# Query bias folded into the projection weights, the keys' constant folded into a column, three partial sums instead of four

## The edit

Four edits. (1) When `Wq` is staged, its first row is broadcast to all partitions and subtracted from every row but the first; the first row becomes the query bias, and the first feature of the normalized input is set to the constant 4 (the input's scale). The projection then includes the bias: the two evictions on ScalarE and the one on VectorE take no bias column, and each takes both heads (128x512) at once instead of one head (128x256) at a time. The shift is made on VectorE for the first quarter and on GpSimd for the other three. (2) The key tile gets a 129th column that holds a constant; ScalarE's squared sum includes it and writes straight to the argument of the norm, so VectorE's scale-and-add is left out and GpSimd waits for ScalarE. (3) Three partial sums instead of four, taken in turn; all are read back after all experts' products, in the order 2, 0, 1. (4) The sums are read, added and stored in eight pieces instead of four.

```diff
-NACC = 4
+NACC = 3
-ACC_OF = [(e + 1) % 3 for e in range(21)] + [1, 2, 3, 1, 2, 3, 1, 2, 3, 2, 3]
+ACC_OF = [e % 3 for e in range(32)]
+READ_ORDER = (2, 0, 1)
...
-                sp.dma_start(stage_q[:, :, n], Wq.rearrange("(c p) n -> p c n", p=P)[:, :, n]).then_inc(ld_q[g], 16)
+                sp.dma_start(first_row[:, 1, n], Wq[0, n].partition_broadcast(P)).then_inc(ld_row0[g], 16)
+                sp.dma_start(stage_q[0:1, 0, n], bq[n].rearrange("(o n) -> o n", o=1)).then_inc(ld_q[g], 16)
+                sp.dma_start(stage_q[1:P, 0, n], Wq[1:P, n]).then_inc(ld_q[g], 16)
+                sp.dma_start(stage_q[:, 1, n], Wq[P:2 * P, n]).then_inc(ld_q[g], 16)
...
-            sp.dma_start(prow[0:NH, :], bq.rearrange("(h d) -> h d", d=HD)).then_inc(ld_rows, 16)
...
+            sp.wait_ge(shifted_0, 1)
+            sp.wait_ge(shifted, NKV - 1)
             load_experts(STAGED, RESIDENT - STAGED, ld_w)
...
-            for n in range(NACC):
-
-                sp.wait_ge(y_done, -(-(n + 1) * B * H // EW))
+            sp.wait_ge(y_done, -(-NACC * B * H // EW))
+            for n in READ_ORDER:
+
                 sp.wait_ge(added[n], 16 * ACC_OF.count(n))
...
-                        high_part(ld_q[g], 16, wq_h[:, :, q_cols(g)], stage_q[:, :, q_cols(g)])
+                        high_part(shifted if g else shifted_0, max(g, 1), wq_h[:, :, q_cols(g)], stage_q[:, :, q_cols(g)])
...
-                    act_e.activation(k_sq[:, :], kv_sb[rw % 2][:, 0:HD], ACT.Square,
-                                     accum_out=ssk[:, :]).then_inc(ssk_ready, 1)
+                    act_e.activation(k_sq[:, :], kv_sb[rw % 2][:, 0, :], ACT.Square, scale=RK_MUL**0.5,
+                                     accum_out=norm_arg[:, NF - 1:NF]).then_inc(ssk_ready, 1)
...
-                    for n in range(2):
-                        h = gw * HPG + bw * 2 + n
-                        ins = act_e.activation(qT_h[:, h, :], q_ps[rw % 2][:, n * GT:(n + 1) * GT], ACT.Identity,
-                                               bias=bq_s[:, h:h + 1])
+                    act_e.copy(qT_h[:, h0:h0 + 2, :].rearrange("p h t -> p (h t)"), q_ps[rw % 2][:, :])
                     wait(act_e, sumsq_done, W)
-                    for n in range(2):
-                        h = gw * HPG + bw * 2 + n
-                        ins = act_e.activation(q_sq[:, n, :, :].rearrange("p b t -> p (b t)"),
-                                               q_ps[rw % 2][:, n * GT:(n + 1) * GT], ACT.Square, bias=bq_s[:, h:h + 1])
-                    ins.then_inc(q_squared, 1)
+                    act_e.activation(q_sq[:, :, :, :].rearrange("p n b t -> p (n b t)"), q_ps[rw % 2][:, :],
+                                     ACT.Square).then_inc(q_squared, 1)
...
+            dve.memset(xn[:, :, 0:1], X_SCALE)
+
+            def shift_first():
+
+                dve.wait_ge(consts, 1)
+                dve.tensor_scalar(not_first[:, :], ident[:, 0:1], -1.0, 1.0, ALU.mult, ALU.add).then_inc(row0_step, 1)
+                dve.wait_ge(row0_step, 1)
+                dve.wait_ge(ld_row0[0], 16)
+                dve.tensor_scalar(first_row[:, 0, q_cols(0)], first_row[:, 1, q_cols(0)], not_first[:, 0:1], None,
+                                  ALU.mult).then_inc(row0_step, 1)
+                dve.wait_ge(row0_step, 2)
+                dve.wait_ge(ld_q[0], 48)
+                dve.tensor_tensor(stage_q[:, :, q_cols(0)], stage_q[:, :, q_cols(0)], first_row[:, :, q_cols(0)],
+                                  ALU.subtract).then_inc(shifted_0, 1)
...
-                if has(U + AHEAD_K, NU):
-                    dve.wait_ge(ssk_ready, U + AHEAD_K + 1)
-                    dve.tensor_scalar(norm_arg[:, NF - 1:NF], ssk[:, :], RK_MUL, RK_ADD, ALU.mult, ALU.add).then_inc(rk_arg, 1)
...
-                    for n in range(2):
-                        h = gw * HPG + bw * 2 + n
-                        ins = dve.scalar_tensor_tensor(qT_l[:, h, :], q_ps[rw % 2][:, n * GT:(n + 1) * GT], bq_s[:, h:h + 1],
-                                                       qT_h[:, h, :], ALU.add, ALU.subtract)
-                    ins.then_inc(q_split, 1)
+                    h0 = gw * HPG + bw * 2
+                    dve.tensor_tensor(qT_l[:, h0:h0 + 2, :].rearrange("p h t -> p (h t)"), q_ps[rw % 2][:, :],
+                                      qT_h[:, h0:h0 + 2, :].rearrange("p h t -> p (h t)"), ALU.subtract).then_inc(q_split, 1)
...
+            def shift(g):
+                pool.wait_ge(row0_step, 1)
+                pool.wait_ge(ld_row0[g], 16)
+                pool.tensor_scalar(first_row[:, 0, q_cols(g)], first_row[:, 1, q_cols(g)], not_first[:, 0:1], 1.0,
+                                   ALU.mult, ALU.mult).then_inc(row0_later, 1)
+                pool.wait_ge(row0_later, g)
+                pool.wait_ge(ld_q[g], 48)
+                pool.tensor_tensor(stage_q[:, :, q_cols(g)], stage_q[:, :, q_cols(g)], first_row[:, :, q_cols(g)],
+                                   ALU.subtract).then_inc(shifted, 1)
+
             def slot(i, r, has):
                 U = i * UPG + r
+                if isinstance(i, int) and U + UPG in (1, 2, 3):
+                    shift(U + UPG)
                 if has(U + AHEAD_K, NU) or has(U + AHEAD_K - 1, NU):
 
+                    if has(U + AHEAD_K - 1, NU):
+                        pool.wait_ge(rq_arg, U + AHEAD_K)
                     if has(U + AHEAD_K, NU):
-                        pool.wait_ge(rk_arg, U + AHEAD_K + 1)
-                    else:
-                        pool.wait_ge(rq_arg, U + AHEAD_K)
+                        pool.wait_ge(ssk_ready, U + AHEAD_K + 1)
```

More of the change, by code:

```diff
@@ L50 @@
 RK_MUL, RK_ADD = RK_C2 / (HD * Q_SCALE**2), RK_C2 * RMS_EPS
+RK_EPS_COLUMN = (RK_ADD / RK_MUL)**0.5
 AHEAD_S, AHEAD_K, AHEAD_Q = 2, 5, 6
@@ L97, in xattn_moe_program @@
         STAGED = -(-(QW + OW + KVW) // EW)
+        first_row = arena[:, STAGED * EW:STAGED * EW + QW].rearrange("p (c n) -> p c n", c=C)
         wo_h, wo_l = sb("wo_h", [P, NH, H], F16), sb("wo_l", [P, NH, H], F16)
@@ L110, in xattn_moe_program @@
         q_sq = sb("q_sq", [P, 2, GS, P])
-        kv_sb = [sb(f"kv_sb{n}", [P, 2 * HD]) for n in range(2)]
-        k_sq = sb("k_sq", [P, HD])
+        kv_sb = [sb(f"kv_sb{n}", [P, 2, HD + 1]) for n in range(2)]
+        k_sq = sb("k_sq", [P, HD + 1])
         kn = [sb(f"kn{n}", [P, HD]) for n in range(2)]
-        ssk = sb("ssk", [P, 1])
         NF = GS * 2 + 1
@@ L143, in xattn_moe_program @@
         empty_row = sb("empty_row", [P, ROW])
-        prow = sb("prow", [NH + 2, P])
+        prow = sb("prow", [2, P])
         wcls_sb = sb("wcls_sb", [NE, H])
         cols = sb("cols", [P, 160])
-        bq_s, kqw = sb("bq_s", [P, NH]), sb("kqw", [P, 1])
+        kqw, not_first = sb("kqw", [P, 1]), sb("not_first", [P, 1])
         wclsT = cols[:, 32:160].rearrange("p (c n) -> p c n", c=C)
@@ L171, in xattn_moe_program @@
         ld_w, ld_wl, ld_xe = sem("ld_w"), sem("ld_wl"), [sem(f"ld_xe{n}") for n in range(NXE)]
-        ld_acc = [[sem(f"ld_acc{n}_{c}") for c in range(4)] for n in range(NACC)]
+        ld_acc = [[sem(f"ld_acc{n}_{c}") for c in range(8)] for n in range(NACC)]
         table_clear, sums_clear, x2_stored, rows_out = sem("table_clear"), sem("sums_clear"), sem("x2_stored"), sem("rows_out")
@@ L178, in xattn_moe_program @@
         const_step, consts, w_high, w_low = sem("const_step"), sem("consts"), sem("w_high"), sem("w_low")
+        ld_row0, row0_step, row0_later = [sem(f"ld_row0_{g}") for g in range(NKV)], sem("row0_step"), sem("row0_later")
+        shifted_0, shifted = sem("shifted_0"), sem("shifted")
         cols_ps, cols_sb, cols_ready = sem("cols_ps"), sem("cols_sb"), sem("cols_ready")
@@ L186, in xattn_moe_program @@
             sem(n) for n in ("q_done", "q_squared", "q_split", "sumsq_done", "rq_arg"))
-        kv_done, kv_copied, ssk_ready, rk_arg, norm_ready, kn_ready, vh_ready, v_split = (
-            sem(n) for n in ("kv_done", "kv_copied", "ssk_ready", "rk_arg", "norm_ready", "kn_ready", "vh_ready", "v_split"))
+        kv_done, kv_copied, ssk_ready, norm_ready, kn_ready, vh_ready, v_split = (
+            sem(n) for n in ("kv_done", "kv_copied", "ssk_ready", "norm_ready", "kn_ready", "vh_ready", "v_split"))
         kT_done, kTh_ready, kT_split = sem("kT_done"), sem("kTh_ready"), sem("kT_split")
@@ L252, in xattn_moe_program @@
         out_v = out.rearrange("b s d -> s b d")
-        CH = 4
+        CH = 8
         sums = [arena[:, n * B * H:(n + 1) * B * H].rearrange("p (t d) -> p t d", d=H) for n in range(NACC)]
@@ L276, in _ @@
                 sp.dma_start(kv_c[:, c, :, 1, :], Wv[rows, :].rearrange("p (g d) -> p g d", d=HD)).then_inc(ld_kv, 16)
-            sp.dma_start(prow[0:NH, :], bq.rearrange("(h d) -> h d", d=HD)).then_inc(ld_rows, 16)
-            sp.dma_start(prow[NH:NH + 1, :], qn_w.rearrange("(o d) -> o d", o=1)).then_inc(ld_rows, 16)
-            sp.dma_start(prow[NH + 1:NH + 2, :], kn_w.rearrange("(o d) -> o d", o=1)).then_inc(ld_rows, 16)
```

(55 more changed lines are left out.)

## The program it belongs to

```python
q = layernorm(x) @ Wq + bq            # 16 heads of 128
k, v = ctx @ Wk + bk, ctx @ Wv + bv   # 4 heads of 128
q, k = rmsnorm(q, qn_w), rmsnorm(k, kn_w)
x = x + softmax(q @ k.T / sqrt(128) + mask) @ v @ Wo
h = layernorm(x)
ids, w = top8(softmax(h @ w_cls.T) + bias)
x = x + sum over chosen experts e < 32 of w_e * (silu(g) * u) @ w_down[e],  (g, u) = split(h @ w_gate_up[e])
```

## Where the time went without the edit

| quantity | value |
|---|---|
| median of 3 runs | 597.92 us (596.05 to 598.63) |
| profiled execution, its span | 601.76 us, 599.3 us |
| TensorE products, weight loads, busy | 481.6 us (80%), 408.9 us (68%) |
| VectorE, ScalarE, GpSimd busy | 443.8 us (74%), 382.9 us (64%), 361.4 us (60%) |
| chain that ended last: TensorE, VectorE, GpSimd, issue, ScalarE, DMA | 21%, 20%, 17%, 15%, 12%, 12% of the span |
| 0 to 25 us: DMA share | 0.82 |
| 50 to 465 us: TensorE, VectorE, ScalarE, GpSimd busy | 388.0, 366.7, 331.5, 276.4 us of 415 |
| 550 to 600 us: DMA share, VectorE busy | 0.86, 22.1 us |

### Profiler output for the unedited kernel

One profiled execution on the slowest core, in us unless ns is written; L12 is line 12 of the kernel. 1 busy time (PEld: TensorE's weight loads), 2 busy tenths in 40 slices (PEclk: granted clock), 3 DMA queues, 4 the chain that ended last, 5 costly groups with the idle time before them and its releaser, 6 DMA issues.

```text
span 599.3 us, 13231 instructions
## 1 busy us (share of the span) xinstructions
PE 481.6 (80%) x4203; PEld 408.9 (68%) x4203; DVE 443.8 (74%) x1451; ACT 382.9 (64%) x1348; POOL 361.4 (60%) x385
## 2 busy tenths in 40 slices
PE   3689999999999999999999999999863008888600
PEld 2577888898898898789789878988642006666400
DVE  3678989989989988998998899799773202444336
ACT  3589888887888788798878879888631002333100
POOL 1244444444887679488768948867847671777520
PEclk9799999999999999999999999999986557999955
DMA  7900999100520150042010001002600003788889
GB/s 184 300 21 7 311 334 353 45 2 1 191 85 2 60 172 1 0 157 76 0 60 24 1 0 45 7 1 69 190 1 30 6 7 87 133 137 144 206 229 364
DMA packets 57583, 60.57 MB, mean 101 GB/s; under 512 B 7954, under 2 KB 52921, under 8 KB 57540
## 3 DMA queue, kind: packets, MB, share of 16 engines
q1 hardware_dynamic: 46788, 53.69, 28.5%
q0 software_dynamic: 10752, 6.35, 7.2%
HBM read 37.94 MB, written 38.88 MB: 128 GB/s over the span
## 4 chain that ended last, share of the span: by engine, by line
PE 21%; DVE 20%; POOL 17%; issue 15%; ACT 12%; DMA 12%; SPq 2%; DVEq 0%; POOLq 0%; ACTq 0%
POOL expert_rows L1019 11%; PE bank L371 11%; DMA token_sums<-q_parts 8%; ACT prob L635 6%; PE bank L477 4%; DVE prob L914 4%; POOL prob L1057 3%; PE bank L515 3%; POOL norm L1031 3%; DVE nb L923 2%; DVE oT_l L890 2%; DMA q_parts<-expert_rows 2%; DVE arena L988 1%; DVE pT_l L884 1%; DMA arena<-L_xattn_Wq 1%
## 5 line engine op out<-in xcount | busy, mean ns | idle before, releaser
L1019 POOL DMA_INDIRECT expert_rows<-sendbuf,slot_idx x112 | 113.3, 1012 | 37.0 <-issue 27.9
L635 ACT ACTIVATE prob<-prob,nb 128x128 f32<-128x128 f32 x256 | 99.5, 393 | 29.6 <-DVE nb L923 29.5
L1057 POOL TENSOR_TENSOR prob<-prob,rps 128x512 f32<-128x512 f32 x64 | 69.1, 1080 | 71.5 <-DVE rps L952 71.0
L1031 POOL TENSOR_TENSOR norm<-norm_arg,mhalf 128x5 f32<-128x5 f32 x65 | 77.1, 1185 | 44.7 <-DVE norm_arg L899 44.3
L371 PE MATMUL bank<-xT_h,arena 128*128 128x256 f16 x512 | 97.4, 278 | 0.5 <-DVE xT_l L748 0.4
L477 PE MATMUL bank<-wo_h,oT_h 128*128 128x256 f16 x256 | 70.3, 275 | 10.4 <-DVE oT_l L890 10.1
L515 PEld LDWEIGHTS bank<-ones,q_sq 128*128 128x128 f32 x512 | 67.6, 194 | 11.9 <-ACT q_sq L619 3.4
L1075 POOL DMA_INDIRECT token_sums<-q_parts x32 | 49.5, 1547 | 37.2 <-DVE q_parts L976 17.9
L914 DVE SCALAR_TENSOR_TENSOR prob<-bank,norm,mask_sb 128x128 f32<-128x128 f32 x256 | 71.4, 340 | 0.0
L371 PE MATMUL bank<-xT_l,arena 128*128 128x256 f16 x256 | 71.2, 278 | 0.0
L477 PE MATMUL bank<-wo_h,oT_l 128*128 128x256 f16 x256 | 70.1, 274 | 0.0
(11 more groups left out here) (146 smaller groups left out, 1320.9 us busy)
## 6 DMA issues: line engine op xcount, KB each, us to landing
arena<-token_sums SPq DMA_DIRECT2D x16, 512.0 KB, 6.5
token_sums<-zeros SPq DMA_DIRECT2D x3, 2048.0 KB, 8.0
expert_rows<-empty_row SPq DMA_DIRECT2D x1, 4624.0 KB, 20.0
q_parts<-expert_rows SPq DMA_DIRECT2D x32, 144.5 KB, 2.6
arena<-L_ffn_w_gate_up SPq DMA_DIRECT2D x2, 1792.0 KB, 15.4
arena<-L_ffn_w_gate_up SPq DMA_DIRECT2D x2, 1280.0 KB, 19.5
xg<-x SPq DMA_DIRECT2D x8, 256.0 KB, 3.4
cg<-ctx SPq DMA_DIRECT2D x8, 256.0 KB, 2.9
```

The costliest lines, as they stand in the source:

```text
L635: ins = act_e.activation(p_h, p_h, ACT.Exp, bias=nb[r % 2][:, h:h + 1], accum_out=psm[r % 2][:, h:h + 1])
L1019: pool.indirect_dma_start(out=table, out_offset=bass.IndirectOffsetOnAxis(ap=idx[:, bb, k:k + 1], axis=0), in_=rows[:, bb, :], in_offset=N ...
L1031: pool.tensor_tensor(norm[:, (r + AHEAD_K - 1) % UPG, :], norm_arg[:, :], mhalf[:, :], ALU.pow).then_inc(norm_ready, 1)
L1057: pool.tensor_tensor(prob[k][:, :, :], prob[k][:, :, :], rps[k][:, :].rearrange("p (h o) -> p h o", o=1).to_broadcast([P, HPG, P]), ALU.mu ...
```

## On the chip

The edit cost 5.7% of the run time.

The changed kernel takes 631.85 us (631.47 to 634.79, 4 runs) against 598.27 us before (596.05 to 601.28, 4 runs), a ratio of 1.0568, 95% interval 1.0512 to 1.0625: slower by 34 us.

The account below looks back on a forecast made before the run. The prediction took the long middle stretch to be held by a chain passing between TensorE (21%), VectorE (20%), GpSimd (17%) and ScalarE (12%). It summed 597.9 - 8 + 5 - 7 = 588 us, range 578 to 598.

Parts of the forecast that it names:

- The middle stretch, 8 us gained: Between first and last output correction: merged VectorE and ScalarE instructions save 11 us, counted as 8 as TensorE or GpSimd binds sooner.
- 6% off either engine's busy time: Middle stretch: merged instructions save about 6% of VectorE's or ScalarE's busy time; on their third of the chain, 11 us.
- The start, 5 us lost: Before the first norms: 1 MB of broadcast rows and GpSimd's shift, about 3 us a group, lose 5 us.
- 6.94 us: Start of the kernel before: ScalarE was said to wait already 6.94 us for the query weights.
- The tail, 7 us gained by adding first and reading after: End of kernel: three sums read after undisturbed scatter-adds, 2 MB less read, nearly all reading late; 7 us gained.
- The strongest way to the other side, 605 us: Middle stays bound by TensorE and GpSimd, start loses 10 us, late reads cancel the tail's gain: 605 us; slower given 0.09.

## Review

### Why the prediction was wrong

The main cause is the shape of a transfer. To put the bias in the place of the first weight row, each quarter's load was cut so that one transfer has 127 rows, and it ran on one of the sixteen DMA engines: the DMA share was 0.06 to 0.07 at 25 to 26 GB/s, its rows of 2 KB followed one another every 0.08 us, and the quarters came 11.7 and 12.3 us apart. With nothing but these transfers put into the kernel before it took 636.4 instead of 599.4 us. With the 127 rows cut into 15 and 112 the changed kernel took 599.6 us, and with 14 and 113 it took 629.3 us.

- **The middle stretch, 8 us gained: right in kind, too large.** It gained 5.0 us (397.2 to 392.2 us from the first output correction to the last). The merged instructions cost what was priced (0.580 and 0.676 us against 0.579 and 0.685), but of the 28.3 us that ScalarE saved, 15.3 stand as a longer wait for GpSimd's norm, which is not faster (1.19 us each, before and after). The prediction took 6% off either engine's busy time; over the whole span VectorE's fell by 3.5% (443.8 to 428.3 us) and ScalarE's by 7.5% (382.9 to 354.0). What each merged instruction gave was not tried alone.
- **The start, 5 us lost: the step that failed.** The prediction counted 1 MB of broadcast rows and about 3 us of GpSimd a quarter. The start lost 40.8 us (first output correction at 92.4 instead of 51.6 us). It priced the bytes and the new arithmetic and never looked at the new row counts of the transfers that carry the old bytes; these cost 32.2 us, the difference that cutting them into 15 and 112 made to the start. It also read 6.94 us as ScalarE's wait for query weights; that is a transfer from issue to landing, and ScalarE waited 5.2 us for it.
- **Shift and broadcast by themselves were undersized too.** With the transfers mended the start still lost 8.6 us, and without broadcast and shift the kernel took 590.6 us with the start of before. GpSimd's part was sized well (2.34 and 0.69 us a quarter), but three quarters follow one another there ahead of the first norm, which came at 30.65 us instead of 21.67. By the prediction's own 3 us three of them make 9, where it counted 5 for the whole start.
- **The tail, 7 us gained by adding first and reading after: right, slightly large.** It gained 5.3 us. First to last addition took 11.2 us less, all of it in the last four, where reads had run beside them (landings of 6.6 to 9.8 us instead of 3.7 to 4.5), and reading late gave back 6.3 us. The trace shows the two together; no run took them apart.
- **The strongest way to the other side, 605 us,** doubled the start's loss and cancelled the gains, which by its own terms adds up to 608 us. It pointed at the right stretch, but with the price of the same mechanism, so it stayed 27 us short.

The sum by measured terms is +40.8 - 5.0 - 5.3 = +30.5 us, the difference of the profiled spans (599.3 to 629.8 us). With the transfers mended it is +8.6 - 5.3 - 4.9 = -1.6 us, and that kernel's time ratio was 0.9996 (0.9970 to 1.0022): what is left of the change pays in the middle and the tail just what its shift costs at the start. Both gains came again in the four variants of the changed kernel: 391.9 to 393.9 us for the middle and 144.6 to 146.6 for the tail, against 397.2 to 397.9 and 150.5 to 150.8 in the two runs of the kernel before.

### What to carry to other kernels

When a change cuts one row out of a load, look at the row count of each piece, not at its bytes: here 112 rows were shared out, and 113 or 127 rows ran on one engine at 0.08 us a row. A weight shift that saves a little in every unit has to be paid before the first unit starts, so place it where the first units don't queue behind it. Busy time saved on one engine in a ring of waits can come back as its wait for the next one (here 15.3 of 28.3 us); count only what the ring can give.

### What the runs showed of the hardware that was not expected

- One DMA engine alone moved 25 to 26 GB/s, a row of 2 KB every 0.08 us. The transfer issued right behind the 127 rows, an ordinary one of 128, held the issuing queue for 4.6 to 9.9 us, where behind 112 rows it took 0.43 us; what the queue waits for there stays open. Unrelated loads came late too: those of the output weights were issued from 52.8 us on instead of from 15.5 us (21.1 us with 15 and 112 rows).
- VectorE and GpSimd held each other up. In the kernel with 15 and 112 rows VectorE's split of the second query quarter into high and low part (timeline) took 2.95 us where the same form took 1.22 us for the first; without broadcast and shift, with GpSimd idle beside it, the second took 1.23 us (last line):

```profile
12.65 1.22 DVE L681 SCALAR_TENSOR_TENSOR arena<-arena 128x1024 f16<-128x1024 f32 x1
...
24.75 2.95 DVE L681 SCALAR_TENSOR_TENSOR arena<-arena 128x1024 f16<-128x1024 f32 x1 [5.72 <-ACT arena L581]
```

```profile
19.59 1.23 DVE L678 SCALAR_TENSOR_TENSOR arena<-arena 128x1024 f16<-128x1024 f32 x1 [1.96 <-ACT arena L578]
```

  The slow one began while GpSimd's subtraction ran and ended 1.08 us after it (26.62 and 27.70 us). GpSimd's masking of the next row began at 26.59 us, took 1.66 instead of 0.69 us, and ended 0.55 us after the split. The Trainium skill, "SBUF — State Buffer", section "SBUF: two separate sides", says that VectorE, where it has two inputs in SBUF (the on-chip memory), and GpSimd, where it reads SBUF, share a pair of ports that whichever starts first holds for a whole instruction. These times agree with it.
